# A graph network of four layers on one core: the gathers of the last layer in tiles of 127 edges

### What does this kernel compute?

```python
def _L3_gnn_ref(feat, src, dst, ws0, wn0, b0, ws1, wn1, b1, ws2, wn2, b2):
    def _mean_agg(h, src, dst, deg):
        summed = jax.ops.segment_sum(h[src], dst, num_segments=N_NODES)
        return summed / deg[:, None]
    def _sage_layer(h, src, dst, deg, w_self, w_neigh, b):
        h_neigh = _mean_agg(h, src, dst, deg)
        return jax.nn.relu(h @ w_self + h_neigh @ w_neigh + b)
    ...
    h = _sage_layer(feat, src, dst, deg, ws0, wn0, b0)
    h = _sage_layer(h, src, dst, deg, ws1, wn1, b1)
    h = _sage_layer(h, src, dst, deg, ws2, wn2, b2)
    return h
...
h = jnp.maximum(_layernorm(x, axis=-1), 0.0)
x = x + _L0_gnn_ref(h, edge_attr_64, src, dst, ...)
h = jnp.maximum(_layernorm(x, axis=-1), 0.0)
x = x + _L1_gnn_ref(h, edge_index, edge_attr_16, ...)
h = jnp.maximum(_layernorm(x, axis=-1), 0.0)
x = x + _L2_gnn_ref(h, src, dst, ...)
h = jnp.maximum(_layernorm(x, axis=-1), 0.0)
x = x + _L3_gnn_ref(h, src, dst, ...)
```

### What was edited?

The passes of layers 0 to 2 stay as they are. The three passes of the last layer cut the same edges into 1680 tiles of 127 edges, 105 trips of 16. They gather, compare and multiply on 127 partitions. The row numbers, relative destinations and first destinations for that cut come from two new inputs, which are loaded into the free `big` buffer after layer 1 and worked into `src_idx`, `rel` and `base` before the loop over the nodes that ends layer 2.

```diff
--- before.py
+++ after.py
@@ -29,6 +29,9 @@
 HALF = U // 2
 NT = -(-E // (P * U)) * U
 NIT = NT // U
+ET = 127
+NT3 = -(-E // (ET * U)) * U
+NIT3 = NT3 // U
 CHUNKS = -(-N // P)
 ROWS = CHUNKS * P
 COLS = ROWS + P
@@ -58,7 +61,7 @@
     WCOLS += _cols
 
 
-def gnn(nc, x_in, src_in, dst_in, next_in, dstrow_in, prevrow_in, ea_in, ef_in, pack_in, out):
+def gnn(nc, x_in, src_in, dst_in, next_in, dstrow_in, prevrow_in, src3_in, dst3_in, ea_in, ef_in, pack_in, out):
     ctx = ExitStack()
     with ctx:
         def sb(name, shape, dt=F32):
@@ -81,9 +84,9 @@
         part_lo = big[0:D, COLS // 2:COLS].bitcast(BF16)
         x_nm = sb("x_nm", [P, CHUNKS * D])
         h_nm = sb("h_nm", [P, CHUNKS * D])
-        src_idx = sb("src_idx", [P, NT + U], I32)
-        base = sb("base", [1, NT + HALF], I32)
-        rel = sb("rel", [P, NT + HALF], BF16)
+        src_idx = sb("src_idx", [P, NT3 + U], I32)
+        base = sb("base", [1, NT3 + HALF], I32)
+        rel = sb("rel", [P, NT3 + HALF], BF16)
         rel_end = sb("rel_end", [P, NT + HALF], BF16)
         deg = sb("deg", [P, CHUNKS])
         rdeg = sb("rdeg", [P, CHUNKS, 1])
@@ -142,6 +145,8 @@
 
             def __init__(self, k, name, rows):
                 self.k, self.rows, self.width = k, rows, widths[k]
+                self.edges, self.trips = (P, NIT) if k < 3 else (ET, NIT3)
+                self.trips_before = min(k, 3) * NIT + max(k - 3, 0) * NIT3
                 self.msg = (msg_f[:, 0:U * self.width]).rearrange("p (t f) -> p t f", t=U)
                 self.idx_ready = sem(f"{name}_idx_ready")
                 self.s_ready = sem(f"{name}_s_ready")
@@ -162,7 +167,7 @@
         def pool_gathers(pool, ps, used, unit):
 
             n, q = U // unit, 4 // unit
-            with pool.Fori(0, NIT) as i:
+            with pool.Fori(0, ps.trips) as i:
                 for g in range(4):
                     pool.wait_ge(used, i * n + (g + 1) * q)
                     if g % 2 == 0:
@@ -170,8 +175,8 @@
                     hold(pool)
                     for j in range(4 * g, 4 * g + 4):
                         pool.indirect_dma_start(
-                            out=ps.msg[:, j, :], out_offset=None, in_=table[ps.k],
-                            in_offset=bass.IndirectOffsetOnAxis(ap=idxw[:, j:j + 1], axis=0)
+                            out=ps.msg[0:ps.edges, j, :], out_offset=None, in_=table[ps.k],
+                            in_offset=bass.IndirectOffsetOnAxis(ap=idxw[0:ps.edges, j:j + 1], axis=0)
                         ).then_inc(gathered[j], 16)
 
         def act_idx(act, ps, col, half):
@@ -180,7 +185,7 @@
                            ACT.Copy).then_inc(ps.idx_ready, 1)
 
         def tile_landed(eng, ps, i, j):
-            eng.wait_ge(gathered[j], i * 16 + (ps.k * NIT + 1) * 16)
+            eng.wait_ge(gathered[j], i * 16 + (ps.trips_before + 1) * 16)
 
         def half_landed(eng, ps, i, half):
 
@@ -198,7 +203,8 @@
 
 
             for j in js:
-                dve.tensor_scalar(out=S[:, j % U, :], in0=w("iota"), scalar1=column[:, bass.ds(i * U + j, 1)],
+                dve.tensor_scalar(out=S[0:ps.edges, j % U, :], in0=w("iota")[0:ps.edges],
+                                  scalar1=column[0:ps.edges, bass.ds(i * U + j, 1)],
                                   scalar2=None, op0=ALU.is_equal).then_inc(ps.s_ready, 1)
 
         def dve_add(dve, ps, b, i, js, first=0):
@@ -228,6 +234,8 @@
         back_sb = sem("back_sb")
         s_load_x = sem("s_load_x")
         s_load = sem("s_load")
+        s_load3 = sem("s_load3")
+        s_base3 = sem("s_base3")
         s_comb = sem("s_comb")
         out_stored = sem("out_stored")
         s_setup = sem("s_setup")
@@ -416,6 +424,8 @@
             store_loop(CZ, "act.tab", tb_f, table_nm[2], NF)
             barrier(sp, "sp")
 
+            for k, a in enumerate((src3_in, dst3_in, dst3_in[0:1, :].to_broadcast([ET, NT3]))):
+                sp.dma_start(big[0:ET, k * NT3:(k + 1) * NT3].bitcast(I32), a).then_inc(s_load3, 16)
 
             with sp.Fori(0, NIT) as i:
                 for h in range(2):
@@ -423,6 +433,7 @@
                     sp.dma_start(mask[:, h, :], mask_dram[0:1, bass.ds((i * 2 + h) * HALF * P, HALF * P)]
                                  .to_broadcast([D, HALF * P])).then_inc(mask_in_sem[h], 16)
             barrier(sp, "sp")
+            sp.dma_start(base[:, 0:NT3], dst3_in[0:1, :]).then_inc(s_base3, 16)
             store_loop(DY, "dve.normed", hs_f, table_nm[3], NF)
             barrier(sp, "sp")
             barrier(sp, "sp")
@@ -442,9 +453,9 @@
         @block.gpsimd
         def _(pool):
 
-            pool.memset(src_idx[:, NT:NT + U], 0).then_inc(s_zero, 1)
-            pool.memset(base[:, NT:NT + HALF], 0).then_inc(s_zero, 1)
-            pool.memset(rel[:, NT:NT + HALF], 0.0).then_inc(s_zero, 1)
+            pool.memset(src_idx[:, NT:NT3 + U], 0).then_inc(s_zero, 1)
+            pool.memset(base[:, NT:NT3 + HALF], 0).then_inc(s_zero, 1)
+            pool.memset(rel[:, NT:NT3 + HALF], 0.0).then_inc(s_zero, 1)
             pool.memset(rel_end[:, NT:NT + HALF], 0.0).then_inc(s_zero, 1)
             pool.wait_ge(s_zero, 4)
             pool.memset(agg[D:P, :], 0.0).then_inc(s_zero, 1)
@@ -512,7 +523,7 @@
             def sum_pass(ps):
 
                 act_idx(act, ps, 0, 0)
-                with act.Fori(0, NIT) as i:
+                with act.Fori(0, ps.trips) as i:
                     act.wait_ge(ps.used, i * U + U)
                     act_idx(act, ps, i * U + HALF, 1)
                     act.wait_ge(ps.used, i * U + HALF + U)
@@ -786,7 +797,7 @@
             def sum_pass(ps):
                 dve.sem_inc(ps.added, 4)
                 dve_s(dve, ps, 0, rel, range(HALF))
-                with dve.Fori(0, NIT) as i:
+                with dve.Fori(0, ps.trips) as i:
                     b = dve_bases(bass.ds(i * U, U))
                     for j in range(U):
                         dve_add(dve, ps, b, i, [j])
@@ -931,6 +942,17 @@
 
             setup(dve.memset(hT[D:D + 1], 1.0))
 
+            dve.wait_ge(s_load3, 3 * 16)
+            src3, dst3, base3, hi3, lo3 = (big[0:ET, k * NT3:(k + 1) * NT3].bitcast(I32) for k in range(5))
+            rel3_f = big[0:ET, 5 * NT3:6 * NT3]
+            setup(dve.tensor_scalar(hi3, src3, 7, None, ALU.logical_shift_right))
+            setup(dve.tensor_scalar(lo3, src3, P - 1, None, ALU.bitwise_and))
+            setup(dve.scalar_tensor_tensor(out=src_idx[0:ET, 0:NT3], in0=lo3, scalar=float(CHUNKS), in1=hi3,
+                                           op0=ALU.mult, op1=ALU.add))
+            setup(dve.tensor_tensor(rel3_f, dst3, base3, ALU.subtract))
+            setup(dve.tensor_copy(rel[0:ET, 0:NT3], rel3_f))
+            dve.wait_ge(s_base3, 16)
+
             def loop_d(k, x, y):
 
                 m = k - 1
@@ -1029,7 +1051,7 @@
                         waits(j)
                     pe.wait_ge(ps.s_ready, i * U + j + 1)
                     pe.wait_ge(ps.added, i * U + j + 1)
-                    mm(acc_slot(j, ps.rows), message(j), S[:, j, :]).then_inc(ps.summed, 1)
+                    mm(acc_slot(j, ps.rows), message(j)[0:ps.edges], S[0:ps.edges, j, :]).then_inc(ps.summed, 1)
 
 
             pe.sem_inc(PL0.summed, U)
@@ -1233,7 +1255,7 @@
 
             def sage_pass(ps):
                 pe.sem_inc(ps.summed, U)
-                with pe.Fori(0, NIT) as i:
+                with pe.Fori(0, ps.trips) as i:
                     sum_tiles(ps, i, range(U), lambda j: ps.msg[:, j, :], waits=lambda j: tile_landed(pe, ps, i, j))
                 barrier(pe, "pe")
 
@@ -1301,6 +1323,11 @@
 
     def tiles(v):
         return np.ascontiguousarray(v.reshape(NT, P).T)
+
+    pad3 = NT3 * ET - E
+
+    def tiles3(v):
+        return np.ascontiguousarray(v.reshape(NT3, ET).T)
 
     def rows(v):
         return np.ascontiguousarray(v.reshape(NT // P, P, P).transpose(1, 0, 2).reshape(P, NT))
@@ -1338,6 +1365,8 @@
 
     arrays = dict(x_nm_in=np.ascontiguousarray(x_p), src_in=tiles(src_p), dst_in=tiles(dst_p),
                   next_in=tiles(next_p), dstrow_in=rows(dst_p), prevrow_in=rows(prev_p),
+                  src3_in=tiles3(np.pad(a(src), (0, pad3))),
+                  dst3_in=tiles3(np.pad(a(dst), (0, pad3), constant_values=N)),
                   ea_in=np.ascontiguousarray(ea_p.reshape(NT // HALF * P, HALF * D)),
                   ef_in=np.ascontiguousarray(ef_p), pack_in=pack)
     nc = bacc.Bacc("TRN2", target_bir_lowering=False, num_devices=1)
```

### Where does the old version spend its time?

One profiled execution on the slowest core, in us unless ns is written; L12 is line 12 of the kernel. 1 busy time (PEld: TensorE's weight loads), 2 busy tenths in 40 slices (PEclk: granted clock), 3 DMA queues, 4 the chain that ended last, 5 costly groups with the idle time before them and its releaser, 6 DMA issues. The chain is left out here.

```text
span 13736.9 us, 226355 instructions
## 1 busy us (share of the span) xinstructions
PE 9486.5 (69%) x42998; PEld 6160.1 (45%) x42999; DVE 6106.3 (44%) x22046; ACT 1750.1 (13%) x4458; POOL 9645.6 (70%) x10092
## 2 busy tenths in 40 slices
PE   6888888888888877777765555556666665555554
PEld 5666665666666544554542222224444444222222
DVE  4333333455555456666663333334333333333334
ACT  1000002344444310000010000001000001000000
POOL 6777773677777357777747777775777775777776
PEclk5555555677767655555555555555555556555555
DMA  3333331222222111111111111111122121111111
GB/s 103 85 85 86 85 85 35 49 49 49 50 49 49 28 32 39 39 39 39 39 30 26 26 26 26 26 25 57 53 53 53 53 53 35 26 26 26 26 26 31
DMA packets 448603, 622.74 MB, mean 45 GB/s; under 512 B 179649, under 2 KB 188609, under 8 KB 448322
## 3 DMA queue, kind: packets, MB, share of 16 engines
q0 software_dynamic: 319488, 382.32, 13.9%
q1 hardware_dynamic: 129090, 240.14, 5.2%
HBM read 541.11 MB, written 80.64 MB: 45 GB/s over the span
## 5 line engine op out<-in xcount | busy, mean ns | idle before, releaser
L172 POOL DMA_INDIRECT arena<-table,idxw x9984 | 9527.0, 954 | 3315.9 <-issue 2643.0
L1005 PE MATMUL PS<-arena 128*64 128x128 f32 (+3 forms) x28300 | 6385.3, 391 | 3663.9 <-DVE agg L210 1402.3
L1005 PEld LDWEIGHTS PS<-arena 128*64 128x64 f32 (+3 forms) x28300 | 4023.7, 204 | 5831.9 <-issue 3497.8
L210 DVE TENSOR_TENSOR agg<-PS,agg 64x128 f32 (+2 forms) x9984 | 2859.6, 286 | 5621.3 <-PE PS L1005 5208.5
L201 DVE TENSOR_SCALAR arena<-W,rel 128x128 f32<-128x128 f32 x8360 | 2223.2, 282 | 9.7 <-SPq L136 9.3
L179 ACT ACTIVATE idxw<-src_idx 128x8 int32 (+1 forms) x1254 | 260.7, 208 | 7503.5 <-PE PS L1005 7406.4
L1005 PE MATMUL PS<-W,arena 17*128 17x64 f32 (+6 forms) x5092 | 1068.0, 394 | 97.5 <-ACT arena L505 51.1
L1005 PEld LDWEIGHTS PS<-W,arena 17*128 17x128 f32 (+3 forms) x5092 | 1013.8, 301 | 185.8 <-issue 113.4
L582 ACT ACTIVATE arena<-PS 128x320 bf16<-128x320 f32 x1672 | 730.8, 437 | 1289.6 <-PE PS L1101 1279.0
L924 DVE TENSOR_TENSOR_SCAN arena<-arena,PS 64x512 f32<-64x512 bf16 x416 | 529.1, 1272 | 584.5 <-PE PS L1188 582.8
L1005 PE MATMUL PS<-ident_b,big 128*128 128x128 bf16 (+1 forms) x3344 | 687.2, 239 | 39.8 <-ACT arena L582 32.4
(11 more groups left out here) (99 smaller groups left out, 1974.9 us busy)
## 6 DMA issues: line engine op xcount, KB each, us to landing
arena<-table,idxw POOLq DMA_INDIRECT x9984, 2.4
arena<-ea_in SPq DMA_DIRECT2D x208, 256.0 KB, 3.0
edge_term<-arena SPq DMA_DIRECT2D x208, 256.0 KB
arena<-edge_term SPq DMA_DIRECT2D x208, 256.0 KB
arena<-scan_mask SPq DMA_DIRECT2D x208, 128.0 KB, 2.9
arena<-ef_in SPq DMA_DIRECT2D x208, 64.0 KB
table<-arena SPq DMA_DIRECT2D x56, 224.0 KB, 1.9
table<-arena SPq DMA_DIRECT2D x21, 448.0 KB, 2.5
```

The lines of the kernel that those rows point to most:

```text
L172: pool.indirect_dma_start(out=ps.msg[:, j, :], out_offset=None, in_=table[ps.k], in_offset=bass.IndirectOffsetOnAxis(ap=idxw[:, j:j + 1], ...
L210: dve.tensor_tensor(out=win, in0=acc_slot(j, ps.rows), in1=win, op=ALU.add).then_inc(ps.added, 1)
L1005: return pe.matmul(out_, lhsT, rhs, start=start, stop=stop)
```

### How long did it take before?

| | |
|---|---|
| measured time | 13743.54 us, median of 3 |
| the profiled execution's span | 13736.9 us |
| GpSimd (POOL) busy | 9645.6 us, 70% |
| TensorE (PE) busy | 9486.5 us, 69% |
| VectorE (DVE) busy | 6106.3 us, 44% |
| ScalarE (ACT) busy | 1750.1 us, 13% |
| gathers (L172) | 9984, 9527.0 us busy, 954 ns each |
| the third-last pass runs | about 7147 to 9260 us of the span |
| a stretch inside it, 8000 to 9200 us | 945 gathers, TensorE's granted clock 0.50 |

### Did it help?

Change in run time: +58.9%.

The changed kernel takes 21836.6 us (median of 4 runs, 21827.6 to 21851.2) against 13744.1 us before: 1.589 times as long, 95% interval 1.587 to 1.592. The loss is 8092 us.

A forecast was written before the change was run, and what follows sets the result against it. The prediction took GpSimd's gathers to bound the last layer's three passes: 13744 us plus 68 us of additions is 13812 us, less 655 us for gathers 0.13 us cheaper, so 13160 us; range 12350 to 13840 us.

The forecast's parts named there:

- GpSimd paces the passes, by preparing transfers and not by moving data: Last layer's three passes: GpSimd sets the pace at 1.25 to 1.27 us a tile; twice the bytes cost it nothing.
- 48 more tiles at 1.26 us, and 7 us of index set-up, 68 us: Sure additions: 60 us for the last layer's extra tiles, some 7 us for VectorE's index set-up; 13812 us with unchanged gather.
- 127 rows are dealt to fewer engines than 128: Last layer's gathers: 128 rows divide evenly among 16 DMA engines, 127 don't, so fewer engines may get rows; no size.
- Fewer engines mean fewer lists for GpSimd to fill, so the gather gets 0.13 us cheaper: Last layer's gathers: GpSimd fills fewer lists, estimated 0.13 us off each, 655 us off the kernel before additions.
- The worse form, rows prepared one by one, at 504 us for each 0.1 us: Last layer's gathers: uneven rows prepared singly cost 504 us per 0.1 us; no own chance, slower overall 0.45.
- the case of an unchanged gather plus a little: Strongest way to slower: 127 rows prepared in the same 0.95 us, 13812 us; range end 13840 us; slower overall 0.45.
- The lower end, 12350 us: Fast end of the range for the whole kernel, which spans two separate likely values of the gather, 12350 to 13840 us.
- On one engine the data would land in about 5.5 us, inside the 10 us of the index halves: Last layer's gathers: landing grows from 2.5 to about 5.5 us, inside the eight-tile, 10 us distance at which index halves are reused.

### Why was the prediction wrong?

The main cause: a gather of 127 rows keeps GpSimd busy for 2.540 us, one of 128 rows for 0.944 to 0.967 us, and in the last layer's three passes GpSimd sets the pace. (Below, a ring is the list of transfers prepared for one DMA engine, and an entry is the place of one row, or of one 4-byte filler, in it. Rings and entries are inferred from packet sizes and bytes.) At 0.305 us between gathers a tile went from 1.264 us (the mean of the three passes) to 2.845 us, and 5040 x 1.581 = 7968 us of the 8092 us lost. With gathers of 128 rows put back into the changed kernel it took 13871 us; with gathers of 127 rows alone put into the kernel before, whose tiles then lack their 128th row, it took 21617 us.

- *GpSimd paces the passes, by preparing transfers and not by moving data.* Right, and the reason why the loss is this large. Rows of 512 B cost GpSimd no more than rows of 256 B, before (0.944 against 0.966 us) or after (2.540 us in both). It waited neither for landed data nor for a full queue: the first gather of a pass, with none before it for 20 us, took 2.60 us.
- *48 more tiles at 1.26 us, and 7 us of index set-up, 68 us.* Right in size: with the gather at 128 rows the passes were 62 us longer and the step ahead of them 8 us. What the sum left out is a stall of 85 us in layer 2. The new index loads, on 127 partitions, ran at 26 to 27 GB/s for most of their time, stood ahead of the first mask load in SyncE's queue, and kept VectorE waiting for 99 us; on 126 partitions they peaked at 332 GB/s and there was no stall; on 125 and 122 VectorE waited 21 and 50 us. The prediction said that these loads start under an earlier stage, and did not ask what was queued behind them.
- *127 rows are dealt to fewer engines than 128.* Right: 127 rows of 256 B left eight packets of up to 4096 B, the share of a single engine, where 128 rows had left one packet of 2048 B for each of 16. With tiles of 126, 125 and 122 edges the packet sizes and bytes are those of 14 x 9, 5 x 25 and 2 x 61 rows. The Trainium skill, DMA: Bandwidth & Descriptors, in the section on why a DMA increments its semaphore by 16, states the rule: the largest number of engines up to 16 that divides the leading size, which gives 16 for 128 partitions and 1 for 127. By that rule the packets of all five row counts agree; the exception that the section gives for some direct copies from GpSimd did not show in these gathers.
- *Fewer engines mean fewer lists for GpSimd to fill, so the gather gets 0.13 us cheaper.* This step failed, and with it the sign: the gather got about 1.58 us dearer. The number of lists doesn't fall. By the bytes moved, all 16 rings get as many entries as the one with the most rows, 4-byte fillers where an engine has no row. At 127 rows these are 127 entries on each ring instead of 8. GpSimd's time follows that count and not the number of packets, which was 144 a gather with 256 B rows and 272 with 512 B rows at the same 2.540 us: 0.944 to 0.966 us at 8 entries, 0.987 to 0.998 at 9, 1.200 at 25, 1.659 at 61, 2.540 at 127, about 13 ns an entry. The 0.13 us had no measurement behind it. The profile before did show two packets an engine, but not what GpSimd does per engine.
- *The worse form, rows prepared one by one, at 504 us for each 0.1 us.* This came nearest to what happened, and the price was right: 1.58 us more on 5040 gathers. But it was named without a size and left out of the range, whose upper end was the case of an unchanged gather plus a little. With no gather of another row count in the trace, this branch had no less behind it than the cheaper gather. A bound was at hand: if all 0.944 us went into the 8 entries of a ring, 127 of them would take 15 us, so the profile bounded the loss only from far above, and the upper end of the range should have said so. The lower end, 12350 us, had no working either: it needs 0.29 us off a gather.
- *On one engine the data would land in about 5.5 us, inside the 10 us of the index halves.* 6.5 us were measured with 256 B rows and 8.1 us with 512 B rows. The estimate was low. It added the engine time of a 256 B gather, 2.8 us, to the landing of a 512 B one; in the 128-wide pass, with the DMA engines 20.1% busy and 402 gathers in 500 us, the same working gives 4.0 us and 6.5 us in all. But within the passes GpSimd never waited for data or indices, so that part of the path stayed free, helped by tiles that now come 2.845 us apart.

VectorE's comparisons grew from 272 ns to 544 ns in the first 64-wide pass and from 277 ns to 1672 ns in the 128-wide one, and held no gather up. That is an effect of the long gathers: with 128-row gathers beside them the comparisons on 127 partitions took 274 ns, and beside 127-row gathers those on 128 partitions took 1078 and 820 ns. The Trainium skill, SBUF — State Buffer, on who interferes with whom, tells of a port pair that VectorE in some modes and GpSimd share as an exclusive lock. The stretching fits that; no run separated the port from other causes, so it is argued and not shown.

### What carries over to other kernels?

Give a gather from GpSimd a number of rows that 16 divides (128 is the one measured here), and if some rows are not wanted, fetch them all the same: here leaving out the 128th row cost 1.58 us a gather. Where a row count must change, look at its largest divisor up to 16 and count rows / divisor, since GpSimd's time followed that number in the five counts measured. Plain loads deserve the same look: here those on 127 partitions were slow, and what stood behind them in their queue waited, by less on 122 and 125 partitions and not at all on 126.

### What did the hardware show beyond expectation?

- GpSimd's time for a gather was 0.872 us plus 13.1 ns for each row in the fullest share, for row counts that 16 doesn't divide (the line goes through 25 and 127; 61 lies 0.014 us below it and 9 within 0.01 us of it). 128 rows cost 0.011 to 0.033 us less than the line.
- Neither the bytes of a row nor the number of packets entered: 2.540 us for 144 packets of a 256 B gather and for 272 of a 512 B one.
- By the packet sizes, the engines without rows are not left alone: each gets a 4-byte filler for every row of the one that works. A 127-row gather of 256 B rows moves 40.1 KB for 32.5 KB of rows.
- While three loads of about 833 KB on 127 partitions were under way, the core's DMA engines moved 26 to 27 GB/s for most of the time and 48 to 49 at the start, against a peak of 332 GB/s in the same place on 126 partitions.
